# Turning the row factors of a graph-attention kernel on TensorE instead of VectorE, and reordering what stands around it

## The chip, the core and the metric

The kernel runs on one core of one Trainium2 chip. The metric is the device time of one execution in microseconds; the kernel before takes 670.99 us (median of 3 runs, 670.85 to 671.0). A core has five engines that run side by side, each with a queue of its own: TensorE (PE; its weight loads are PEld), VectorE (DVE), ScalarE (ACT), GpSimd (POOL) and SyncE (SP, which issues most of the transfers). They wait for one another through semaphores.

## The reference

For each of 16 graphs with 512 nodes of 384 features, a graph attention layer with 12 heads of 32 features, gated, added to its input, and normalised over the features:

```
h    = einsum('bnd,ade->bane', x, W);  th = tanh(h)
attn = leaky_relu(th @ w_src + (th @ w_dst)^T, 0.2)
attn = softmax(where(adj, attn, -999))
g    = elu(attn @ h + b);  gate = sigmoid(x @ H_w.T + H_b)
out  = layernorm(x + gate * g + (1 - gate) * x)
```

The kernel never forms the scores of a pair of nodes by an exponential of the whole matrix. With s the source score and d the destination score of a node, the weight of an edge is, up to factors that the softmax divides out, `max(v[n], u[m]) * adj`, where v and u are small exponentials, one number per node and head. VectorE makes one such tile of 128 x 512 for each head and each chunk of 128 neighbours, and TensorE multiplies it with the values.

## The kernel before, in words

The 16 graphs (b) are worked one after another in steps. In every step 512 nodes stand in C = 4 chunks (c) of 128 partitions, and the 12 heads in HP = 6 pairs (j). Each engine has its own order of work, written out by hand in a function `step`; the middle twelve of the 16 steps are a loop of two steps. Nothing plans the order at run time: an instruction starts when those ahead of it on its engine are done and its semaphores have come.

Step b does the attention of graph b, and beside it the features, the scores and the gate of graph b + 1 or b, and the elementwise end of graph b - 1.

- VectorE: `edges` (L771 to L790) makes 8 edge tiles `ew` for each pair j (48 a step), into 16 slots. Between them it does what the dictionary `between` says: the head sums (L751), the maxima of the scores (L755, L759), the scores relative to the maximum (L767, L768), the reciprocal and the quotient of a finished pair (L798, L803), the elu (L811), and `turn_v` (L721).
- TensorE: `attend(b, q, j)` multiplies the 8 tiles of a pair (L1022, 16 matmuls), `features` and `gates` are nine matmuls each for a chunk (L930), `transpose_out` turns a pair's output back, four transposes into bank TR (L1030), `max_T` and `max_all` spread the maximum (L960, L964), `means` makes the bias sums.
- ScalarE: `copy_out(b, q, j)` takes a pair's output from the bank OUT to `att_T` (L522), `features` makes the tanh and the copy, `gates` copies, `exps` makes u, v and the factor column of `vals` by five small operations (L487 to L496), `row_sums`, `split` and others do the end of one graph and the preparation of another.
- GpSimd: products for the scores, `values`, and elementwise work; SyncE: loads and stores.

The row factor v is needed with nodes along the free axis and the same on all partitions. ScalarE writes it with nodes on partitions, `v[128, 4, 32]`, of which 12 columns a chunk are used. VectorE turns it in blocks of 32 x 32 (`turn_v`, between edge tiles 1 and 2 of pair 4). SyncE stores it with four DMAs, one for each group of 32 partitions, in the internal array `v_rows`, waits until they have landed, and loads two heads at a time, spread over all partitions, into one of three places of `v_all`. The loads of pairs 0 to 2 of the next graph follow the store in SyncE's queue (`store_v`, `load_v`, `step`).

For the first graph there is no time for the store: `spread_first` spreads v for the first two heads on TensorE (L996), ScalarE copies them to `v_all` (L444), and edge tiles start after that. In the last step (`step_last`) there is no next graph, and ScalarE does the end of graph 14 and of graph 15.

Of the kernel before, what the change touches and what calls it, by code (L numbers as in the profile page):

```python
# [8 lines left out]
ALU = mybir.AluOpType  # L9
# [3 lines left out]
P = 128  # L13
# [6 lines left out]
def gat_layernorm(nc, x, xT, adjT, W, HwT, w_rows, bias, H_b, out):  # L20
# [20 lines left out]
    DVE_SETUP = 13  # L41
    WARM = 12
    VSLOTS = 3
    VB = 32
# [3 lines left out]
    with ctx:  # L48
# [6 lines left out]
        def sem(name):  # L55
# [38 lines left out]
        v = sb("v", [P, C, VB])  # L94
        bias_row = sb("bias_row", [P, E])
        zeros = sb("zeros", [P, P], BF16)
        v_turn = sb("v_turn", [P, C, VB])
# [44 lines left out]
        mean_first_ps = TR[:, 0:H // 4]  # L142
        V_FIRST = [TR, HG[1]]

# [3 lines left out]
            scores mxT_done mxb_done exps_done v_turned vals_done  # L148
# [39 lines left out]
        def _(sp):  # L188
            def before():
# [13 lines left out]
                sp.wait_ge(S["st_v"], 16 * P // VB)  # L203
# [18 lines left out]
            def step(b, q, first, last, ahead=True):  # L222
# [21 lines left out]
                if not last:  # L244
                    store_v(b + 1, 1 - q)
                    sp.wait_ge(S["st_v"], 64 * b + 128)
# [14 lines left out]
        def _(pool):  # L261
            g = nc.gpsimd

            def before():
# [60 lines left out]
            def values(b, q):  # L325
                if not isinstance(b, int) or b:
                    pool.wait_ge(S["add_bias_done"], 16 * b)
                pool.wait_ge(S["exps_done"], NEX * b + 5)
# [96 lines left out]
        def _(act):  # L425
            a = nc.scalar

            def before():
# [12 lines left out]
                exps(0, 0)  # L441
                for k in range(2):
# [6 lines left out]
                a.activation(gate_bias_off, gate_bias_hi, ACT.Copy, scale=low_row[:, 0:1]).then_inc(S["gate_bias_split"], 1)  # L449

# [34 lines left out]
            def exps(b, q):  # L485
                act.wait_ge(S["scores"], NSC * b + 3)
                a.activation(s_pos[:], s_rel[:], ACT.Relu).then_inc(S["exps_done"], 1)  # L487
                act.wait_ge(S["exps_done"], NEX * b + 1)
                act.wait_ge(S["v_turned"], b)
                a.activation(v[:, :, 0:H], s_pos[:], ACT.Exp, scale=ALPHA - 1).then_inc(S["exps_done"], 1)  # L490
                act.wait_ge(S["scores"], NSC * b + 4)
                a.activation(u[:, q], d_rel[:], ACT.Exp, scale=1 - ALPHA).then_inc(S["exps_done"], 1)
                act.wait_ge(S["exps_done"], NEX * b + 2)
                a.activation(s_pos[:], d_rel[:], ACT.Exp, scale=ALPHA).then_inc(S["exps_done"], 1)
                act.wait_ge(S["exps_done"], NEX * b + 4)
                a.activation(vals[:, q, :, :, E], s_pos[:], ACT.Copy, scale=LIFT).then_inc(S["exps_done"], 1)  # L496
# [73 lines left out]
            def step(b, q, first, last, ahead=True):  # L570
                if last:
                    step_last(b, q)
                    return
                features(b + 1, 0)
                if first:
                    out_biases(0, 0)
                    copy_out(b, q, 0)
# [22 lines left out]
                copy_out(b, q, 3)  # L600
                gates(b, 3)
# [71 lines left out]
        def _(dve):  # L673
            ve = nc.vector

            def before():
                ve.memset(d_max_c[:], 0.0).then_inc(S["dve_setup"], 1)
                ve.memset(d_max_r[:], 0.0).then_inc(S["dve_setup"], 1)
                ve.memset(v[:], 0.0).then_inc(S["dve_setup"], 1)
# [4 lines left out]
                dve.wait_ge(S["dve_setup"], 7)  # L684
# [445 lines left out]
```

## Time and profile before

| | before |
|---|---|
| median of 3 runs | 670.99 us |
| the profiled execution, and its span | 670.99 us, 668.9 us |
| granted TensorE clock, mean over the span | 0.994 |
| TensorE matmul busy | 646.2 us, 97% |
| TensorE weight load busy | 366.9 us, 55% |
| VectorE busy | 646.5 us, 97% |
| ScalarE busy | 447.7 us, 67% |
| GpSimd busy | 565.1 us, 84% |

The span is the time from the first to the last instruction of the profiled execution; the 2.1 us between it and the time of the execution lie outside. A busy share says how much of the span an engine was executing, not that it set the pace. The chain of waits is followed back from the last instruction, at each step to what released it. A wait row names the engine and line that waited, what it waited for, the sum, the number of times and the longest. A matmul's end is modelled and its duration holds a latency that overlaps with the next one, so the distance between starts, or a piece of the chain, is what a matmul costs in a row of them.

### The profile page before, as it was taken

To read this page: it belongs to the slowest core of one execution; us is meant where nothing else is said; L and a number is where in the kernel's file an instruction comes from. 1 tells how busy PE (TensorE), PEld (TensorE's weight loads), DVE (VectorE), ACT (ScalarE), POOL (GpSimd) and SP (SyncE) were. 2 spreads that over 40 slices of the span, in tenths; PEclk is the share of its full clock that TensorE was granted. 3 is DMA by queue.
4 is the path that set the end of the run, shared out by engine and by line. 5 is a ranking of instruction groups with operands and counts; after the bars stand their busy time and mean duration, and the time that the engine had idled before them with its cause. 6 is when DMAs were issued, how large, how long until landed. Compare 5 with 4: busy or idle time off the path is not lost.

```text
span 668.9 us, 12479 instructions
## 1 busy us (share of the span) xinstructions
PE 646.2 (97%) x3279; PEld 366.9 (55%) x3279; DVE 646.5 (97%) x1171; ACT 447.7 (67%) x936; POOL 565.1 (84%) x444
## 2 busy tenths in 40 slices
PE   8999999999999999999999999999999999998982
PEld 5554656555565555555555555565656556564530
DVE  7999999999999999999999999999999999999796
ACT  5524558587675867767586775858677585966754
POOL 2536898989989998998989999899989989896482
PEclk9999999999999999999999999999999999999997
DMA  6336558568485766847586585857758485765502
GB/s 205 117 100 196 174 128 235 159 168 243 146 239 139 224 169 164 228 157 233 145 214 180 147 240 144 234 136 202 216 145 227 136 244 140 205 179 146 202 31 95
DMA packets 54715, 117.62 MB, mean 176 GB/s; under 512 B 7074, under 2 KB 32420, under 8 KB 54692
## 3 DMA queue, kind: packets, MB, share of 16 engines
q1 hardware_dynamic: 42180, 81.56, 37.7%
q0 software_dynamic: 4320, 23.59, 18.8%
q10 hardware_dynamic: 8192, 12.19, 5.4%
q8 instruction: 11, 0.18, 0.1%
q14 instruction: 12, 0.10, 0.0%
HBM read 104.35 MB, written 12.98 MB: 175 GB/s over the span
## 4 chain that ended last, share of the span: by engine, by line
PE 80%; ACT 9%; DVE 5%; issue 3%; DMA 1%; POOL 1%; ACTq 0%; SPq 0%; POOLq 0%; DVEq 0%
PE out_T L1022 43%; PE hg L930 30%; PE tr L1030 6%; ACT xT_hi L460 3%; ACT scratch L550 3%; DVE ew L789 2%; ACT att_T L522 2%; DVE sd L751 1%; DMA xT_in<-in_xT 1%; DVE th_w L736 1%; PE hg L960 1%; PE hg L964 0%; ACT scratch L557 0%; POOL th_w L296 0%; DVE hb_sum L725 0%
## 5 line engine op out<-in xcount | busy, mean ns | idle before, releaser
L789 DVE SCALAR_TENSOR_TENSOR ew<-v_all,u,adj 128x512 f32<-128x512 f32 x768 | 524.8, 727 | 1.9 <-DMA v_all<-v_rows 0.9
L1022 PE MATMUL out_T<-ew,vals 128*64 128x512 f32 x1536 | 356.4, 599 | 0.0
L1022 PEld LDWEIGHTS out_T<-ew,vals 128*64 128x64 f32 x1536 | 105.2, 136 | 186.9 <-issue 146.7
L296 POOL TENSOR_TENSOR th_w<-th,score_w 128x768 f32<-128x768 f32 x58 | 127.9, 2206 | 23.4 <-DVE th_w L736 10.2
L522 ACT ACTIVATE att_T<-out_T,out_bias 128x512 f32<-128x512 f32 x96 | 66.1, 689 | 105.1 <-PE out_T L1022 104.7
L930 PE MATMUL hg<-w_hi,xT_hi 128*128 128x384 f32 x384 | 99.5, 367 | 2.7 <-ACT xT_hi L460 1.5
L930 PEld LDWEIGHTS hg<-w_hi,xT_hi 128*128 128x128 f32 x384 | 61.7, 191 | 52.8 <-issue 50.7
L930 PE MATMUL hg<-w_lo,xT_hi 128*128 128x384 f32 x384 | 88.6, 338 | 0.0
L930 PE MATMUL hg<-w_hi,xT_lo 128*128 128x384 f32 x384 | 87.7, 335 | 0.0
L930 PEld LDWEIGHTS hg<-w_lo,xT_hi 128*128 128x128 f32 x384 | 69.5, 188 | 0.0
L930 PEld LDWEIGHTS hg<-w_hi,xT_lo 128*128 128x128 f32 x384 | 68.9, 188 | 0.0
L333 POOL TENSOR_TENSOR vals<-h_sb,vals 128x384 f32<-128x384 f32 x64 | 53.2, 864 | 16.0 <-ACT vals L496 16.0
L1030 PE MATMUL tr<-ident,att_T 128*128 128x128 f32 x384 | 59.8, 278 | 6.6 <-ACT att_T L522 4.8
L339 POOL TENSOR_TENSOR ex<-ex,x_plus 128x1536 f32<-128x1536 f32 x15 | 56.5, 3765 | 7.8 <-ACT x_plus L527 7.8
L302 POOL TENSOR_TENSOR th_w<-th_w 128x384 f32<-128x384 f32 x58 | 58.7, 1013 | 4.5
L307 POOL TENSOR_TENSOR xT_lo<-xT_in,xT_hi 128x384 fp32r<-128x384 f32 x60 | 58.4, 1007 | 0.0
L468 ACT ACTIVATE th<-hg 128x384 f32<-128x384 f32 x64 | 31.1, 487 | 38.4 <-PE hg L930 25.2
L1030 PEld LDWEIGHTS tr<-ident,att_T 128*128 128x128 f32 x384 | 45.3, 144 | 17.4 <-ACT att_T L522 13.4
L347 POOL TENSOR_TENSOR y<-x_in,ex 128x1536 f32<-128x1536 f32 x15 | 52.0, 3469 | 2.8 <-POOL ex L344 2.0
L344 POOL TENSOR_TENSOR ex<-gate,ex 128x1536 f32<-128x1536 f32 x15 | 52.4, 3491 | 1.4
L477 ACT ACTIVATE gate_tanh<-hg 128x384 f32<-128x384 f32 x60 | 27.9, 489 | 34.3 <-PE hg L930 33.0
L803 DVE TENSOR_TENSOR att<-tr,rden 128x256 f32<-128x256 f32 x96 | 39.3, 410 | 0.0
(116 smaller groups left out, 681.4 us busy)
## 6 DMA issues: line engine op xcount, KB each, us to landing
v_all<-v_rows SPq DMA_DIRECT2D x95, 512.0 KB, 4.7
xT_in<-in_xT SPq DMA_DIRECT2D x16, 768.0 KB, 9.3
h_sb<-in_bias POOLq DMA_DIRECT2D x15, 768.0 KB, 6.6
x_in<-in_x SPq DMA_DIRECT2D x15, 768.0 KB, 4.6
gate_tanh<-in_H_b POOLq DMA_DIRECT2D x15, 768.0 KB, 9.5
out<-y ACTq DMA_DIRECT2D x15, 768.0 KB, 3.8
adj_in<-in_adjT SPq DMA_DIRECT2D x16, 256.0 KB, 9.5
v_rows<-v_turn SPq DMA_DIRECT2D x64, 6.0 KB
```

What stands on the lines that cost most here:

```text
L296: g.tensor_tensor(th_w[:, c % 2], th[:, c].unsqueeze(1).broadcast_to([P, 2, D]), score_w[:], ALU.mult).then_inc(S["thw_done"], 1)
L302: g.tensor_tensor(t[:, :, 0:E // 2], t[:, :, 0:E // 2], t[:, :, E // 2:E], ALU.add).then_inc(S["thh_done"], 1)
L307: g.tensor_tensor(xT_lo[:, q, :, n], xT_in[:, :, n], xT_hi[:, q, :, n].bitcast(F32), ALU.subtract).then_inc(S["xlo_done"], 1)
L333: g.tensor_tensor(o[:, :, 0:E], h_sb[:, c].rearrange("p (h e) -> p h e", e=E), o[:, :, E:E + 1].broadcast_to([P, H, E]), ALU.mult).then_in ...
L339: g.tensor_tensor(ex[:], ex[:], x_plus1[:], ALU.subtract).then_inc(S["mixed"], 1)
L344: g.tensor_tensor(ex[:], gate[:], ex[:], ALU.mult).then_inc(S["mixed"], 1)
L347: g.tensor_tensor(y[:], x_in[:], ex[:], ALU.add).then_inc(S["mixed"], 1)
L522: a.activation(att_T[:, j % 2], OUT[:], ACT.Identity, bias=out_bias[:, q, j:j + 1]).then_inc(S["outT_copied"], 1)
L789: ve.scalar_tensor_tensor(out=ew[:, (2 * C * j + i) % SLOTS, :], in0=v_all[:, j % VSLOTS, k], scalar=u[:, q, c, h:h + 1], in1=ADJ[c][:], o ...
L930: last = te.matmul(o, l, r, start=(i == 0), stop=(i == len(mms) - 1))
L1022: te.matmul(OUT[VW * k:VW * k + VW, :], vals[:, q, c, h, :], ew[:, t % SLOTS, :], start=(c == 0), stop=(c == C - 1)).then_inc(S["ew_free"], 1)
L1030: last = te.transpose(TR[:, c * P:(c + 1) * P], att_T[:, j % 2, c * P:(c + 1) * P], ident[:])
```

## The change

The diff does the following.

- `v` is now [128, 4, 12]. TensorE turns it: `transpose_v` makes four transposes into the first 12 partitions of bank HG[0], which wait for all five operations of `exps`; ScalarE's `copy_vT` copies the 12 x 512 result to `v_T`, and one DMA stores it. `turn_v` on VectorE, its 128 x 128 operation, goes. In a step TensorE does `transpose_v(b + 1)` between `attend(b, q, 3)` and `gates(b, q, 3)`, ScalarE does `copy_vT` between `copy_out(b, q, 3)` and `gates(b, 3)`.
- `exps` works in another order: the destination's exponentials first, the source's last; VectorE makes `d_rel` before `s_rel`.
- Before the first step: TensorE does `transpose_v(0)` before `spread_first` and `means_first` after it in place of six warm-up matmuls; VectorE sums the rows (L725, L727) before the first edge tile and not after the eighth; ScalarE makes the output biases before the step; GpSimd splits two chunks of the second graph before `values`. In the first step ScalarE's `copy_out(0)` stands ahead of the features.
- In the last step ScalarE does `x_forms(b - 1)` and `normalise(b - 2)` before `copy_out(b, q, 0)`, not after `gates_last(b, 0)`.

```diff
-                sp.wait_ge(S["st_v"], 16 * P // VB)
+                sp.wait_ge(S["st_v"], 16)
             def store_v(b, q):
-                sp.wait_ge(S["v_turned"], b + 1)
-                for g in range(P // VB):
-                    rows = v_rows[q].rearrange("h (c g k) -> g h c k", g=P // VB, k=VB)[g]
-                    sp.dma_start(rows, v_turn[VB * g:VB * g + H]).then_inc(S["st_v"], 16)
+                sp.wait_ge(S["vT_done"], b + 1)
+                sp.dma_start(v_rows[q], v_T[:]).then_inc(S["st_v"], 16)
...
                 pool.wait_ge(S["pool_setup"], SETUP)
+                pool.wait_ge(S["scores"], 1)
+                for c in range(2):
+                    split_low(1, 1, c)
                 pool.wait_ge(S["dve_setup"], DVE_SETUP)
                 values(0, 0)
-                for c in range(C):
+                for c in range(2, C):
                     split_low(1, 1, c)
...
                 exps(0, 0)
+                copy_vT(0, 0)
...
+                out_biases(0, 0)
...
             def exps(b, q):
                 act.wait_ge(S["scores"], NSC * b + 3)
+                a.activation(s_pos[:], d_rel[:], ACT.Exp, scale=ALPHA).then_inc(S["exps_done"], 1)
+                act.wait_ge(S["exps_done"], NEX * b + 1)
+                a.activation(vals[:, q, :, :, E], s_pos[:], ACT.Copy, scale=LIFT).then_inc(S["exps_done"], 1)
+                a.activation(u[:, q], d_rel[:], ACT.Exp, scale=1 - ALPHA).then_inc(S["exps_done"], 1)
+                act.wait_ge(S["scores"], NSC * b + 4)
+                act.wait_ge(S["exps_done"], NEX * b + 2)
                 a.activation(s_pos[:], s_rel[:], ACT.Relu).then_inc(S["exps_done"], 1)
...
+                a.activation(v[:], s_pos[:], ACT.Exp, scale=ALPHA - 1).then_inc(S["exps_done"], 1)
+
+            def copy_vT(b, q):
+                act.wait_ge(S["vtp_done"], b + 1)
+                act.wait_ge(S["st_v"], 16 * b)
+                a.activation(v_T[:], vtp, ACT.Copy).then_inc(S["vT_done"], 1)
...
                 copy_out(b, q, 3)
+                if not last:
+                    copy_vT(b + 1, 1 - q)
                 gates(b, 3)
...
             def step_last(b, q):
                 elu_exp(b - 1, 1 - q)
                 gate_quarter(b - 1)
+                x_forms(b - 1)
+                normalise(b - 2)
                 copy_out(b, q, 0)
                 gates_last(b, 0)
-                x_forms(b - 1)
-                normalise(b - 2)
...
-                turn_v(0)
-            def turn_v(b):
-                dve.wait_ge(S["exps_done"], NEX * b + 2)
-                dve.wait_ge(S["st_v"], 64 * b)
-                ve.transpose(v_turn[:].rearrange("p c k -> p (c k)"), v[:].rearrange("p c k -> p (c k)")).then_inc(S["v_turned"], 1)
-            def rows_first():
                 dve.wait_ge(S["bias_first"], C)
                 ve.tensor_tensor(hb_sum[:], h_sb[:, 0:2], h_sb[:, 2:4], ALU.add).then_inc(S["rows_first"], 1)
...
+                transpose_v(0)
                 spread_first()
-                warm_up(WARM // 2)
+                means_first()
...
+            def transpose_v(b):
+                pe.wait_ge(S["exps_done"], NEX * b + NEX)
+                for c in range(C):
+                    last = te.transpose(vtp[:, c * P:(c + 1) * P], v[:, c], ident[:])
+                last.then_inc(S["vtp_done"], 1)
...
                 attend(b, q, 3)
 
+                if not last:
+                    transpose_v(b + 1)
                 gates(b, q, 3, last)
```

## Rows read from the trace of the kernel before

**Rows 1.** The page: span, busy time by engine, and the chain by engine.

```profile
span 668.9 us, 12479 instructions
PE 646.2 (97%) x3279; PEld 366.9 (55%) x3279; DVE 646.5 (97%) x1171; ACT 447.7 (67%) x936; POOL 565.1 (84%) x444
PE 80%; ACT 9%; DVE 5%; issue 3%; DMA 1%; POOL 1%; ACTq 0%; SPq 0%; POOLq 0%; DVEq 0%
```

**Rows 2.** Busy time of each engine in one middle step, 298.70 to 337.95.

```profile
core 0: us, PE busy (x) PEld busy (x) DVE busy (x) ACT busy (x) POOL busy (x), PEclk, DMA share, GB/s
298.70:337.95 39.25, 39.12 (x204) 22.40 (x203) 38.79 (x71) 27.92 (x60) 36.91 (x29) 1.00 0.67 187
```

**Rows 3.** The chain of waits inside that step: start us, us, what.

```profile
321.03 3.58 PE out_T L1022 x16
324.62 0.26 PE hg L960
324.88 1.57 PE hg L930 x9
...
330.64 1.78 PE hg L930 x9
...
334.95 1.58 ACT xT_hi L460 x4
```

**Rows 4.** Waits of VectorE from 60 to 618 us: total, times, longest.

```profile
DVE rden L798 <- PE tr L1030: 4.7, 12, 0.5
```

**Rows 5.** VectorE in order of time, the step's `turn_v`: start, duration, idle before.

```profile
329.91 0.29 DVE L721 STREAM_TRANSPOSE v_turn<-v 128x128 f32<-128x128 f32 x1
```

**Rows 6.** ScalarE in order of time, the last of `exps` to `gates(3)`.

```profile
328.34 0.28 ACT L496 ACTIVATE vals<-s_pos 128x48 f32<-128x48 f32 x1
330.79 0.69 ACT L522 ACTIVATE att_T<-out_T,out_bias 128x512 f32<-128x512 f32 x1 [2.16 <-PE out_T L1022]
332.44 0.49 ACT L477 ACTIVATE gate_tanh<-hg 128x384 f32<-128x384 f32 x1 [0.97 <-PE hg L930]
```

**Rows 7.** SyncE's queue in order of time, the same step: store and loads of v.

```profile
330.91 3.23 SPq L211 DMA_DIRECT2D v_rows<-v_turn  x4
335.95 4.59 SPq L215 DMA_DIRECT2D v_all<-v_rows  x3
```

**Rows 8.** The chain of waits before the first edge tile: TensorE's spread.

```profile
20.52 0.89 PE tr L996 x8
```

**Rows 9.** ScalarE, VectorE and TensorE in order of time, start of the program.

```profile
20.37 0.29 ACT L496 ACTIVATE vals<-s_pos 128x48 f32<-128x48 f32 x1
22.34 0.60 ACT L444 ACTIVATE v_all<-hg 128x512 f32<-128x512 f32 x1 [0.30 <-PE hg L996]
...
22.26 5.41 DVE L789 SCALAR_TENSOR_TENSOR ew<-v_all,u,adj 128x512 f32<-128x512 f32 x8 [0.60 <-ACT v_all L444]
27.59 1.66 DVE L725 TENSOR_TENSOR hb_sum<-h_sb 128x768 f32<-128x768 f32 x1
29.28 1.25 DVE L727 TENSOR_TENSOR hb_tot<-hb_sum 128x384 f32<-128x384 f32 x1
...
28.73 0.81 PE L930 MATMUL hg<-w_hi,xT_hi 128*128 128x384 f32 x3
44.17 4.96 PE L1022 MATMUL out_T<-ew,vals 128*64 128x512 f32 x16
```

**Rows 10.** ScalarE, TensorE and VectorE in order of time, in the last step.

```profile
624.42 0.67 ACT L522 ACTIVATE att_T<-out_T,out_bias 128x512 f32<-128x512 f32 x1
625.36 1.58 ACT L527 ACTIVATE x_plus<-x_in,plus 128x1536 f32<-128x1536 f32 x1
626.83 2.49 ACT L563 ACTIVATE y<-y,shift,rstd 128x384 f32<-128x384 f32 x4
629.35 0.39 ACTq L568 DMA_DIRECT2D out<-y  x1
...
625.87 0.60 PE L1030 MATMUL tr<-ident,att_T 128*128 128x128 f32 x4
...
635.49 0.21 DVE L798 RECIPROCAL rden<-tr 128x8 f32<-128x8 f32 x1 [3.63 <-PE tr L1030]
```

More of the change, by code:

```diff
@@ L40, in gat_layernorm @@
     SETUP = 12
-    DVE_SETUP = 13
+    DVE_SETUP = 12
     WARM = 12
     VSLOTS = 3
-    VB = 32
     assert N == 512 and H * E == D and B % 2 == 0
@@ L93, in gat_layernorm @@
         s_pos = sb("s_pos", [P, C, H])
-        v = sb("v", [P, C, VB])
+        v = sb("v", [P, C, H])
         bias_row = sb("bias_row", [P, E])
         zeros = sb("zeros", [P, P], BF16)
-        v_turn = sb("v_turn", [P, C, VB])
+        v_T = sb("v_T", [H, N])
         v_all = sb("v_all", [P, VSLOTS, 2, N])
@@ L141, in gat_layernorm @@
         mean_ps = HG[1][:, D:D + H // 4]
-        mean_first_ps = TR[:, 0:H // 4]
+        mean_first_ps = HG[0][:, D:D + H // 4]
         V_FIRST = [TR, HG[1]]
+        vtp = HG[0][0:H, :]
         names = """st_last ld_w ld_wg ld_cols ld_hb ld_xT ld_x ld_adj st_y st_v ld_v0 ld_v1 ld_v2 ld_b bias_first rows_first spread_first spread_copied
@@ L147, in gat_layernorm @@
             w_hi_done w_lo_done xhi_done xlo_done h_done th_done thw_done thh_done sd_done hcopy_done g_done gate_done add_gate_bias tanh_done add_bias_done hb_sum_done hm_done
-            scores mxT_done mxb_done exps_done v_turned vals_done
+            scores mxT_done mxb_done exps_done vtp_done vT_done vals_done
             ew_ready ew_free outT_copied tr_done inv_done att_done
@@ L245, in step @@
                     store_v(b + 1, 1 - q)
-                    sp.wait_ge(S["st_v"], 64 * b + 128)
+                    sp.wait_ge(S["st_v"], 16 * b + 32)
                     for j in range(VSLOTS):
@@ L327, in values @@
                     pool.wait_ge(S["add_bias_done"], 16 * b)
-                pool.wait_ge(S["exps_done"], NEX * b + 5)
+                pool.wait_ge(S["exps_done"], NEX * b + 2)
                 for c in range(C):
@@ L573, in step @@
                     return
+                if first:
+                    copy_out(b, q, 0)
                 features(b + 1, 0)
-                if first:
-                    out_biases(0, 0)
-                    copy_out(b, q, 0)
                 if not first:
@@ L683, in before @@
                 ve.memset(low_row[:], 0.0).then_inc(S["dve_setup"], 1)
-                dve.wait_ge(S["dve_setup"], 7)
+                dve.wait_ge(S["dve_setup"], 6)
                 for k in range(2):
@@ L766, in relative @@
                     dve.wait_ge(S["mxb_done"], b + 1)
+                    ve.tensor_tensor(d_rel[:], sd[:, 1], m, ALU.subtract).then_inc(S["scores"], 1)
                     ve.tensor_tensor(s_rel[:], sd[:, 0], m, ALU.add).then_inc(S["scores"], 1)
[L768 removed]
                 return [relative]
@@ L823, in step @@
                     if j == 0 and first:
-                        between[8] = [rows_first, gate_low]
+                        between[8] = [gate_low]
                     if j == 1 and first:
@@ L834, in step @@
                         between[7] = scores_rel(b + 1)
-                    if j == 4 and not last:
-                        between[2] = [lambda: turn_v(b + 1)]
                     if j:
@@ L894, in before @@
                 te.sem_inc(S["ew_free"], SLOTS)
-                pe.wait_ge(S["dve_setup"], 4)
+                pe.wait_ge(S["dve_setup"], 3)
                 warm_up(WARM + 2)
@@ L906, in before @@
                 warm_up(WARM // 2)
+                transpose_v(0)
                 spread_first()
-                warm_up(WARM // 2)
+                means_first()
             def warm_up(n):
                 for _ in range(n):
-                    te.matmul(OUT[:], zeros[:], zeros[:].unsqueeze(1).broadcast_to([P, C, P]), start=True, stop=True)
+                    te.matmul(TR[:], zeros[:], zeros[:].unsqueeze(1).broadcast_to([P, C, P]), start=True, stop=True)
             def products(bank, q, c, col, extra, waits={}):
@@ L942, in features @@
                 pe.wait_ge(S["xlo_done"], C * b + c + 1)
-                if c == 0:
-                    pe.wait_ge(S["scores"], NSC * b)
-                elif c == 1 and isinstance(b, int) and b == 1:
-                    pe.wait_ge(S["spread_copied"], 2)
+                if c == 0 and isinstance(b, int) and b == 1:
+                    pe.wait_ge(S["out_bias_done"], 4)
+                elif c == 0:
+                    pe.wait_ge(S["vT_done"], b)
                 elif c == 1:
@@ L1001, in means_first @@
                 pe.wait_ge(S["rows_first"], 2)
-                pe.wait_ge(S["spread_copied"], 1)
+                pe.wait_ge(S["vT_done"], 1)
                 for i in range(H // 4):
```

12 lines of the change are left out of this document (removed).

## The prediction

> **What bounds the kernel now.** I read the page first, then the chain of waits, the waits of single engines, and engines in order of time in one middle step, at the start and at the end. The page doesn't decide it: TensorE and VectorE are both busy for 97% of the span [rows 1]. One middle step lasts 39.25 us, with TensorE busy for 39.12 and VectorE for 38.79 of it [rows 2]. Three things tell them apart. The chain of waits lies on TensorE for 80% and on VectorE for 5% [rows 1]. In a middle step its pieces on TensorE follow one another without a gap: 16 matmuls of a pair in 3.58 us, 0.224 each, then nine for a gate chunk in 1.57 to 1.78 us [rows 3]; VectorE needs 0.68 us a tile (5.41 us for 8 [rows 9]), so eight tiles take longer than their matmuls, and a pair whose matmuls run at 0.224 us wasn't waiting for tiles. And it is VectorE that waits: between 60 and 618 us for the transposes of the last pair, in 12 steps, 4.7 us together, 0.4 us a step [rows 4]. So TensorE sets the pace of the middle steps and VectorE has about 0.4 us a step to spare. What is put on TensorE's queue costs time, and what is taken from VectorE's gives none.
>
> A page of the Trainium skill speaks against this reading. Perfetto Trace Analysis, section Identifying the Most-Contended Engine, says that matmul busy time is a poor measure, that TensorE's headroom is to be judged by how busy its weight loads are, and that occupancy is fair for VectorE. Here weight loads are at 55% and VectorE at 97%, so by that rule VectorE would be the engine to relieve; what follows from it is the first rival.
>
> The profiled execution took 670.99 us, which is also the median of the runs; its span is 668.9 us, and I leave the 2.1 us around it as they are. All sums stand on 670.99.
>
> **The middle steps.** The change adds `transpose_v` for graphs 1 to 15 in 15 steps: four transposes each between a pair and a gate chunk on TensorE. The trace has this operation on other data: transposes and spreads with the identity of 128 columns as the moving operand. Eight of the latter take 0.89 us in the chain, 0.111 each [rows 8], so four are 0.44. Some of it comes back: nine matmuls straight after a pair cost 1.78 us and behind one transpose only 1.57, so that one transpose plus nine is 1.83 against 1.78 without it [rows 3]. The first transpose costs 0.05 and three more 0.33, in all 0.38 us a step. Bounds: 0.2 if narrow weights (12 columns) load so fast that more of it overlaps, 0.60 if it stands alone, as four transposes measure from first start to last end [rows 10]. I take 0.38, since the row with one transpose in just such a place is the nearest. 15 x 0.38 = **+5.7 us** (3.0 to 9.0).
>
> TensorE: Matmul & The Clock Gate in the Trainium skill, section Part 4: PE-mode transpose, gives about 275 ns for one transpose inside a kernel. An estimate from that page alone would be 4 x 0.275 x 15 = 16.5 us; the rows above show starts 0.111 us apart, so the trace doesn't bear out that figure as a cost in a row of them.
>
> Does the added wait stall? `transpose_v` waits for the fifth of `exps`, done at 328.62, while TensorE comes to it at 330.64 after the pair [rows 3, 6]: 2.0 us to spare. The new order of `exps` keeps five operations. Behind it on TensorE are the gate chunk and everything after, so a late `exps` would be paid one to one.
>
> ScalarE gets `copy_vT`, 12 x 512 from PSUM; the nearest are the copies of 128 x 512 at 0.60 [rows 9]. It would run from about 331.4, after the 0.69 us copy of the pair, to 332.0, inside the 0.97 us for which ScalarE idles before the gate copy at 332.44 [rows 6], and that copy itself comes 0.38 later. Hidden, with 0.4 us and the shift to spare; without that cover it costs up to 0.6 a step, since the chain goes on from the gate copy over ScalarE's row sums and splits [rows 3]. That detour shifts with TensorE and absorbs nothing.
>
> SyncE: now the turn is done at 330.20 [rows 5], four issues run from 330.91 to 334.14, and the first load goes at 335.95, 1.8 us behind the last [rows 7]. After: `v_T` at 332.0, one issue of 0.8, the same 1.8 to land: the load goes at about 334.7, 1.2 earlier. 0 us, and if one store landed 2 us later it would begin to delay pair 0's tiles. VectorE loses 0.29 us a step [rows 5], which comes out as a longer wait for the transposes: 0.4 + 0.29 + 0.38, about 1.1 us a step. `features(0)` now waits for `vT_done` of the step before, 9 us old by then: 0. GpSimd's `values` may start earlier, but stands behind other work in its queue: 0.
>
> **The start.** v is complete at 20.66 [rows 9], where before only two operations were needed (about 0.7 us less); the four transposes add 0.4, the 16 spread matmuls 1.8. `copy_vT` fits while they run. The second spread copy then runs about 23.1 to 23.7 against 22.34 to 22.94 [rows 9], so edge tiles could start 0.75 us later. VectorE meanwhile does the two row sums, which start at 21.4 and take between 1.5 us (half as long per column as here, if GpSimd doesn't disturb them) and the 2.9 us of rows 9, so it is free at 22.9 to 24.3. The first eight tiles run 0.75 to 1.9 us later, but the 2.9 us behind them are gone: VectorE gains 1.0 to 2.1 us. TensorE can't use all of it. Its features of graph 1 follow the first pair, so start 0.8 to 1.9 us later than 28.73, and lose the means (0.8); by the third pair, which now takes 4.96 us in place of 3.58 because it waits for tiles [rows 3, 9], there are 1.4 us for VectorE's gain. What is left at that place is 0.5 to 1.6 us. I take **-1.0 us**; bounds -2.1 and +0.5, the latter if the first pair's features come late enough to hold VectorE.
>
> **The last step.** `x_forms` and `normalise` run 625.36 to 629.32, 3.96 us, with a store's issue of 0.39 behind them [rows 10]. They are put ahead of `copy_out(0)` (624.42 to 625.09), which TensorE's transposes need at 625.87: 0.78 us of slack. So these transposes, and the gate chunk and second pair behind them, come 3.96 + 0.39 - 0.78 = 3.6 us later, 3.2 without the issue. No cover: ScalarE's idle time lies later, and VectorE already waits 3.63 us for TensorE at 635.49 [rows 10], from where it makes the rest of the tiles at its own pace, so the delay goes to the end. GpSimd's work on graph 14 starts a microsecond earlier, which the end doesn't need. **+3.5 us** (3.2 to 4.3).
>
> Sum: 670.99 + 5.7 - 1.0 + 3.5 = **679.2 us**, 1.2% slower.
>
> **Rivals.**
> 1. VectorE sets the pace, and TensorE has room. For: equal busy shares, modelled matmul ends. Against: the 0.4 us wait of VectorE each step [rows 4] and the rate of 0.224. It decides for the other side if TensorE has over 0.38 us to spare in each step. Then the turn's 0.29 us is gained 15 times (-4.4), the start gives -1.0, and, with TensorE loose, its delay in the last step is caught up while VectorE makes the remaining tiles: 665.6 us, faster. This is what the Trainium skill's rule would give.
> 2. TensorE has just so much room that its transposes are free, but the order at the end is paid: 670.99 + 0 - 1.0 + 3.5 = 673.5 us. For: only the busy shares; against, the gapless chain [rows 3].
> 3. The added work stalls: the transposes cost their full 0.60 and `copy_vT` sticks out by 0.3 a step, since it needs a round trip TensorE to ScalarE ahead of the gate copy: 15 x 0.9 = 13.5, in sum 687 us. For: ScalarE's detour is on the chain [rows 3]; against: its 0.97 us of idle [rows 6].
> 4. The last step absorbs its delay, all else as forecast: 675.7 us. For: two engines idle there; against: TensorE's chain and the 3.63 us wait.
>
> **How the numbers follow.** Forecast 0.64, rival 1 0.08, rival 2 0.07, rival 3 0.09, rival 4 0.12. The range goes from 673.5, which takes in rivals 2 and 4, to 684.5 (high ends of the transposes' and the last step's bounds together, 670.99 + 9.0 + 4.3 + 0.2). A measurement of this kernel can tell 0.2%, 1.3 us. Faster than that: 0.07, rival 1 but for a part that ends nearer. Rival 1 with the end paid would be 669.1, just outside; within: 0.04, for what lies between it and rival 2. Slower 0.89.
>
> **What would show it.** Right: a middle step of 39.6 us; the row of the new transposes with 60 of them; VectorE's wait at L798 about 1.1 us a step and its busy time down by 4.7 us (16 x 0.29) to 642; ScalarE's wait ahead of the gate copy still there behind `copy_vT`; in the last step the transposes of pair 0 about 3.6 us after the gate chunk ahead of them, with ScalarE as releaser; the first steady TensorE stretch about 1 us earlier than 51.4. Wrong: steps of 39.25 or less, VectorE's wait gone, or a TensorE gap ahead of the new transposes.

## The result, and the profile after

The changed kernel takes 681.7 us (median of 4 runs, 680.98 to 682.39) against 670.97 before; the ratio is 1.0161, 95% interval 1.0143 to 1.0178. It is 1.6% slower. The profiled execution took 681.0 us, its span is 679.2, 10.3 us more than before.

The page of the changed kernel: span, busy time by engine, and the chain by engine, as in [rows 1].

```profile
span 679.2 us, 12546 instructions
PE 650.5 (96%) x3337; PEld 370.7 (55%) x3337; DVE 646.2 (95%) x1154; ACT 455.9 (67%) x952; POOL 565.9 (83%) x444
PE 77%; ACT 10%; DVE 8%; issue 3%; DMA 1%; ACTq 0%; POOL 0%; SPq 0%; POOLq 0%; DVEq 0%
```

TensorE has 58 more matmuls and 4.3 us more work. VectorE lost its 16 turns (4.7 us by their rows) and is yet busy as long as before, less 0.3 us: a turn's row overlaps with its neighbours, so a middle step is busy for only 0.14 us less (38.65 against 38.79 [rows 2]), and four additions at the start take 1.9 us more. Where the 10.3 us are is read best from when TensorE starts a pair (16 matmuls of `out_T`) in both traces, since everything passes through there:

| stretch | before | after | difference |
|---|---|---|---|
| start to pair 3 of the first step | 51.84 | 52.99 | +1.15 |
| from there 14 steps on | 550.04 | 553.72 | +3.68 |
| to pair 0 of the last step | 18.55 | 18.86 | +0.31 |
| pair 0 to pair 1 of the last step | 7.74 | 12.94 | +5.20 |
| to the end of the span | 40.73 | 40.69 | -0.04 |

So nearly four tenths of it are in the middle steps (3.68 + 0.31), half between two pairs of the last step, and the start costs where a gain was forecast.

**A middle step.** Busy time of each engine in one middle step of the changed kernel, from pair 5 to pair 5, with the columns of [rows 2]:

```profile
301.52:341.05 39.53, 39.40 (x207) 22.50 (x209) 38.65 (x70) 28.39 (x61) 36.92 (x29) 1.00 0.66 189
```

Its chain of waits around the new transposes (L1008); compare [rows 3], where the gate chunk follows the pair at once:

```profile
329.79 3.58 PE out_T L1025 x16
333.38 0.54 PE hg L1008 x4
333.91 1.58 PE hg L928 x9
...
338.03 1.58 ACT xT_hi L463 x4
```

The four transposes take 0.54 us and the chunk behind them 1.58 in place of 1.78: 0.34 us more. From the start of pair 3 to that of pair 4 it is 6.13 us (335.85 - 329.72) where it was 5.79 (332.77 - 326.98). The cost is the same in every step but the first: from pair 3 to pair 3 of the next step the changed kernel takes 39.54 or 39.62 us where the kernel before takes 39.24 or 39.31, 0.30 more on the mean of 13 distances; only the first distance is shorter, 39.35 against 39.58. VectorE pays it as waiting, as [rows 4] showed on a smaller scale; here is the same wait, 60 to 618 us:

```profile
DVE rden L797 <- PE tr L1033: 11.2, 14, 0.9
```

ScalarE in order of time in that step, as in [rows 6], with the copy of v between the copy of the pair and the gate copy:

```profile
333.53 0.69 ACT L530 ACTIVATE att_T<-out_T,out_bias 128x512 f32<-128x512 f32 x1 [2.14 <-PE out_T L1025]
334.12 0.57 ACT L504 ACTIVATE v_T<-hg 12x512 f32<-12x512 f32 x1
335.52 0.49 ACT L480 ACTIVATE gate_tanh<-hg 128x384 f32<-128x384 f32 x1 [0.83 <-PE hg L928]
```

The copy ends at 334.69 and ScalarE still idles 0.83 us for TensorE behind it: hidden. So is the store, which SyncE issues at 334.71:

```profile
334.71 0.31 SPq L209 DMA_DIRECT2D v_rows<-v_T  x1
337.95 0.80 SPq L213 DMA_DIRECT2D v_all<-v_rows  x2
```

The loads go 3.24 us behind the start of one store's issue. Counted from the start of pair 3, they go 8.2 us behind it (337.95 - 329.72), where they went 9.0 behind it before (335.95 - 326.98).

**The start.** VectorE in order of time, with the answers to [rows 9]:

```profile
19.69 3.81 DVE L722 TENSOR_TENSOR h_sb<-h_sb,bias_row 128x384 f32<-128x384 f32 x4
23.53 1.49 DVE L724 TENSOR_TENSOR hb_sum<-h_sb 128x768 f32<-128x768 f32 x1
25.06 1.09 DVE L726 TENSOR_TENSOR hb_tot<-hb_sum 128x384 f32<-128x384 f32 x1
26.07 5.34 DVE L788 SCALAR_TENSOR_TENSOR ew<-v_all,u,adj 128x512 f32<-128x512 f32 x8
```

Four bias additions take 3.81 us; before, four took 1.95. GpSimd in the same time, in the changed kernel (its early splits, then `values`):

```profile
18.41 1.95 POOL L308 TENSOR_TENSOR xT_lo<-xT_in,xT_hi 128x384 fp32r<-128x384 f32 x2 [13.51 <-DVE d_max_c L754]
20.95 4.79 POOL L334 TENSOR_TENSOR vals<-h_sb,vals 128x384 f32<-128x384 f32 x4 [0.58 <-ACT v L499]
```

and in the kernel before, where it does nothing until `values`:

```profile
20.90 3.69 POOL L333 TENSOR_TENSOR vals<-h_sb,vals 128x384 f32<-128x384 f32 x4 [16.02 <-ACT vals L496]
```

`values` doesn't start earlier. Taken one by one, the first addition of the changed kernel, beside the splits, takes 1.09 us, the second 0.55, and the last two, beside `values`, 1.20 each; before, each of the four takes 0.55, and the last begins as `values` does. The first tile starts at 26.07 and not at 22.26, and with the 2.9 us of sums gone from behind the eighth tile, VectorE is later by about one microsecond.

That is not all that the start can cost. Two runs further below have the same start code, and in their executions the first tile starts no later, at 25.90 (the last step's order put back) and 25.70 (TensorE kept busy in the last step), but pair 3 only at 53.86 and 54.09, 2.0 and 2.3 us later than before and not 1.15. Between 28 and 32 us the granted clock was 0.50 in both of them and 0.72 in the execution above, behind the same 2.84 us in which TensorE waits for the row sums. The second of them:

```profile
28.00:32.00 4.00, 4.00 (x12) 1.71 (x10) 4.00 (x6) 0.00 (x0) 0.55 (x1) 0.50 0.69 244
```

From the first tile to pair 3 it is 26.92 us above, and 27.96 and 28.39 in these two; it is 26.93 in the run with GpSimd's splits put back, whose clock was 1.00 in that stretch, behind 2.30 us of idle TensorE. So VectorE's work at the start costs about 1 us, and what TensorE's clock adds lies between nothing and 1.5 us, by the execution.

**The last step.** ScalarE and TensorE in order of time, with the answers to [rows 10]:

```profile
629.58 1.57 ACT L535 ACTIVATE x_plus<-x_in,plus 128x1536 f32<-128x1536 f32 x1
631.05 2.49 ACT L571 ACTIVATE y<-y,shift,rstd 128x384 f32<-128x384 f32 x4
633.57 0.39 ACTq L576 DMA_DIRECT2D out<-y  x1
634.08 0.69 ACT L530 ACTIVATE att_T<-out_T,out_bias 128x512 f32<-128x512 f32 x1 [0.54 <-ACT y L571]
...
634.82 1.12 PE L1033 MATMUL tr<-ident,att_T 128*128 128x128 f32 x4 [3.64 <-ACT att_T L530]
635.59 1.31 PE L928 MATMUL hg<-w_hi,xT_hi 128*128 128x384 f32 x3
```

TensorE waits 3.64 us for the copy of pair 0. And then it is slow: four transposes in 1.12 us (0.60 in [rows 10]), three matmuls in 1.31 (0.78 elsewhere). The busy view of 634 to 640 us gives the reason in its third column from the right:

```profile
634.00:640.00 6.00, 5.18 (x22) 4.07 (x24) 4.02 (x8) 1.07 (x2) 5.78 (x3) 0.72 0.57 203
```

The granted clock was 0.72 of full in this stretch, at the lower of its two levels (1.2 GHz) for part of it, behind the 3.6 us of idle TensorE; in the same place before there is no idle time, and the clock is 1.00:

```profile
623.00:630.00 7.00, 7.00 (x40) 4.71 (x38) 7.00 (x13) 6.32 (x8) 2.92 (x1) 1.00 0.26 91
```

The 5.20 us can be taken apart by the rows. The transposes start 9.25 us behind pair 0 (634.82 - 625.57) where they started 5.44 behind it (625.87 - 620.43): 3.81 us of delay. From them to pair 1 it is 3.69 us in place of 2.30: 1.39 us, the clock's part.

### The profile page after: what moved, and what is told of

The parts are those of the page before. It is cut to its first block, busy times and chain, and to the rows that moved or that the text cites. A ratio compares the mean times of both kernels' runs of the same rounds, so it can differ in the third digit from the quotient of the medians.

```text
span 679.2 us, 12546 instructions
## 1 busy us (share of the span) xinstructions
PE 650.5 (96%) x3337; PEld 370.7 (55%) x3337; DVE 646.2 (95%) x1154; ACT 455.9 (67%) x952; POOL 565.9 (83%) x444
## 4 chain that ended last, share of the span: by engine, by line
PE 77%; ACT 10%; DVE 8%; issue 3%; DMA 1%; ACTq 0%; POOL 0%; SPq 0%; POOLq 0%; DVEq 0%
PE out_T L1025 41%; PE hg L928 28%; PE tr L1033 6%; DVE ew L788 4%; ACT xT_hi L463 3%; ACT scratch L558 3%; ACT att_T L530 2%; PE hg L1008 1%; DMA xT_in<-in_xT 1%; DVE sd L750 1%; PE hg L958 1%; DVE h_sb L722 1%; DVE th_w L735 1%; DVE att L802 0%; ACT y L571 0%
## 5 line engine op out<-in xcount | busy, mean ns | idle before, releaser
L1033 PE MATMUL tr<-ident,att_T 128*128 128x128 f32 x384 | 60.4, 280 | 10.3 <-ACT att_T L530 8.4
L308 POOL TENSOR_TENSOR xT_lo<-xT_in,xT_hi 128x384 fp32r<-128x384 f32 x60 | 58.8, 1011 | 13.5 <-DVE d_max_c L754 13.5
L797 DVE RECIPROCAL rden<-tr 128x8 f32<-128x8 f32 x96 | 19.1, 199 | 22.0 <-PE tr L1033 21.4
```

The source lines that it names most:

```text
L308: g.tensor_tensor(xT_lo[:, q, :, n], xT_in[:, :, n], xT_hi[:, q, :, n].bitcast(F32), ALU.subtract).then_inc(S["xlo_done"], 1)
L1033: last = te.transpose(TR[:, c * P:(c + 1) * P], att_T[:, j % 2, c * P:(c + 1) * P], ident[:])
```

## The experiments

All were timed against the kernel before, whose medians were 670.96 to 671.07 in these comparisons. The theory: TensorE sets the middle steps, the start loses by what VectorE does ahead of the first tile, the last step by ScalarE's order and the clock behind it. The rivals are the prediction's and those named with each run.

**The last step's order alone, on the kernel before.**

```diff
                 gate_quarter(b - 1)
+                x_forms(b - 1)
+                normalise(b - 2)
                 copy_out(b, q, 0)
                 gates_last(b, 0)
-                x_forms(b - 1)
-                normalise(b - 2)
```

> The kernel before with only the last step's new order (x_forms and normalise ahead of copy_out(0)). Theory: the delay of TensorE's transposes in the last step goes to the end in full, and the idle time costs some granted clock on top, as in the trace of the changed kernel, where the first to the second pair of the last step take 12.94 us in place of 7.74: +5.2 us, 676.2. Rival (the prediction's rival 4): the last step absorbs it, 671. Second rival: the delay alone counts and the fall of the clock comes from somewhere else in the changed kernel: +3.7, 674.7.

Measured 677.52 us (677.29 to 677.75), ratio 1.0096 [1.0081, 1.0112]: +6.5 us. The whole delay goes to the end, and rival 4 falls. The second rival, the delay without the clock (+3.7), falls too. The time is longer than the theory's +5.2, and the trace says why: the idle time is 3.94 us here, and the clock stayed down for longer behind it, 0.52 of full over six microseconds:

```profile
629.91 1.11 PE L1030 MATMUL tr<-ident,att_T 128*128 128x128 f32 x4 [3.94 <-ACT att_T L522]
```

and the busy view of these six microseconds:

```profile
629.00:635.00 6.00, 5.09 (x18) 4.15 (x20) 3.94 (x8) 1.07 (x2) 5.78 (x3) 0.52 0.54 197
```

Pair 0 to pair 1 takes 13.8 us (620.37 to 634.16). By the rows that is 4.1 us of delay and 1.95 of clock. So the order costs 6.0 to 6.5 alone and 5.2 in the changed kernel's trace. The clock's part isn't a fixed sum: in three more runs with this order and 3.64 us of idle (those on the start, below), pair 0 to pair 1 takes 12.48, 13.01 and 13.50 us.

**The changed kernel with the last step's order put back** (the same lines, reversed).

> The changed kernel with only the last step's order put back. Theory: the parts add, so 5.2 us less than the changed kernel's 681.7: 676.5; from its first to its second pair the last step takes 7.7 us again at full clock. Rival: the parts hide one another, for instance because the longer middle steps leave ScalarE time, and less than 2 us comes back: over 679.5.

Measured 676.69 us (675.97 to 677.17): 5.0 us come back of 681.7. Pair 0 to pair 1 is 7.71 us again. The parts add. What is left over the kernel before, 5.7 us, is the middle steps' 4.0 and the start (2.0 in this execution).

**TensorE's transposes alone, on the kernel before.** Nothing else of the change but their wait for `exps`; the result is thrown away.

```diff
+            def transpose_v(b):
+                pe.wait_ge(S["exps_done"], NEX * b + NEX)
+                for c in range(C):
+                    te.transpose(HG[0][0:H, c * P:(c + 1) * P], v[:, c, 0:H], ident[:])
...
                 attend(b, q, 3)
 
+                if not last:
+                    transpose_v(b + 1)
                 gates(b, q, 3, last)
```

> The kernel before with four transposes of v added on TensorE in each of 15 steps, at the place of the change; VectorE's turn, the store and the orders stay, and nobody reads what these transposes write. Theory: TensorE sets the pace of the middle steps, so they cost 0.27 us a step, as the changed kernel's period shows (4.0 us in all): 675.0, with VectorE's wait for the transposes of the last pair about 0.3 us a step longer. Rival: TensorE has room, and the longer steps of the changed kernel come from its wait for exps or from copy_vT on ScalarE: under 671.7.

Measured 675.63 us (675.54 to 675.84), ratio 1.0068 [1.0054, 1.0082]: +4.7 us, 0.31 a step (pair 3 of the first step to pair 3 fourteen steps on: 554.44 us against 550.04, 4.40 / 14). The rival falls: neither ScalarE's copy nor the new store is in this kernel, and the wait for `exps`, which is, stalls nothing. The last of `exps` is done at 330.54, 1.9 us before the transposes start, and they show no idle time ahead of them:

```profile
330.25 0.29 ACT L496 ACTIVATE vals<-s_pos 128x48 f32<-128x48 f32 x1
332.48 0.60 PE L1011 MATMUL hg<-ident,v 128*12 128x128 f32 x4
```

On the mean of the same 14 distances the changed kernel's steps are 0.26 us longer, not 0.31. A third of the difference (0.24 of 0.72 us) is the first distance, 39.35 against 39.59; in the other 13 it is 0.30 against 0.34 a step, and where that 0.04 went is open.

**VectorE's turn twice, on the kernel before.**

```diff
+                ve.transpose(v_spare[:].rearrange("p c k -> p (c k)"), v[:].rearrange("p c k -> p (c k)"))
                 ve.transpose(v_turn[:].rearrange("p c k -> p (c k)"), v[:].rearrange("p c k -> p (c k)")).then_inc(S["v_turned"], 1)
```

> The kernel before with VectorE's turn of v done twice in every step (the second time into a tile that nobody reads): 0.23 to 0.29 us more on VectorE a step. Theory: VectorE has about 0.4 us a step to spare, so almost nothing: 671.0 to 671.7, and its wait for the transposes of the last pair falls from 0.4 to about 0.1 us a step. Rival (the prediction's rival 1): VectorE sets the pace and the time rises by 15 x 0.23 = 3.5 us or more: 674.5.

Measured 671.35 us (671.08 to 671.63), ratio 1.0004 [0.9995, 1.0013]: no change that can be told. Its wait of VectorE in the same stretch as [rows 4]:

```profile
DVE rden L800 <- PE tr L1032: 3.0, 10, 0.4
```

The wait fell from 4.7 to 3.0 us, as it does when added work eats slack, though not to the expected 0.1 us a step but to 0.2. By starts a second turn takes 0.20 us and not 0.29 (the turn at 330.49, the next tile at 330.69), 3.2 us in 16 steps; from pair 3 of the first step to pair 3 fourteen steps on it is 550.24 us, 0.20 more. Rival 1, which asks for 3 us or more, is gone, by the experiment as by the result: the turn on VectorE was free.

**The start, three ways, from the changed kernel.** First GpSimd's early splits put back:

```diff
-                pool.wait_ge(S["scores"], 1)
-                for c in range(2):
-                    split_low(1, 1, c)
                 pool.wait_ge(S["dve_setup"], DVE_SETUP)
                 values(0, 0)
-                for c in range(2, C):
+                for c in range(C):
                     split_low(1, 1, c)
```

> The changed kernel with only GpSimd's two early splits put back behind its values. Theory: they run beside VectorE's four bias additions, which took 3.81 us in the changed kernel's trace and 1.95 in the trace of before, because both engines work on tensors at the same time; without them the additions take 2 to 3 us, the first tile starts 0.8 to 1.8 us earlier and the kernel ends as much earlier: 680.3 +- 0.6. Rival: the values, which now come earlier too, take the place of the splits and slow the additions as much: 681.7, nothing back.

Measured 680.86 us (680.54 to 682.04): -0.8 on the medians, with ranges that overlap. In the trace the first tile starts at 25.32, 0.4 to 0.75 us earlier than in the three executions of the changed start, and pair 3 of the first step at 52.25; since these three lie 1.1 us apart at pair 3, the first tile is the better measure. The additions still take 3.27 us: without the splits `values` starts at 20.34 (with the change it waits for two operations of `exps` and no longer for all five), and the last two additions run beside it. Both theories have a part, and the two causes aren't a sum: without the splits the earlier `values` makes 1.3 us of the 1.9, and the splits alone, with `values` at its old place, make all of it (the run with the early splits alone, below). In the changed kernel the splits push the last two additions under `values`.

Then the row sums back behind the eighth tile (two places of the edit):

```diff
-                    between[8] = [gate_low]
+                    between[8] = [rows_first, gate_low]
...
                 spread_first()
-                means_first()
+                warm_up(WARM // 2)
```

> The changed kernel with only the row sums put back behind the eighth tile, and with them the means behind the first feature chunk, the output biases behind ScalarE's first feature and the last six warm-up matmuls. Theory: VectorE has no idle time in which the sums could hide, so its work is the same in another order and the time stays: 681.7 +- 0.5, but TensorE no longer idles for 2.84 us before the first pair and its granted clock doesn't fall there. Rival: the sums ahead of the first tile are what costs (2.6 us), and they are hidden when they stand behind it: 679.5 or less.

Measured 679.42 us (678.01 to 681.96): -2.3 on the medians, and the theory misses (the change's means ahead of the first pair, the biases and ScalarE's first features go back with the sums, as the expectation says); pair 3 stands at 51.25, 1.74 to 2.84 earlier than in the three executions of the changed start and 0.6 earlier than before. VectorE in order of time shows what it overlooked:

```profile
28.43 0.95 DVE L726 TENSOR_TENSOR hb_sum<-h_sb 128x768 f32<-128x768 f32 x1
29.41 0.56 DVE L728 TENSOR_TENSOR hb_tot<-hb_sum 128x384 f32<-128x384 f32 x1
```

The same two sums take 1.5 us here and 2.6 in the changed kernel: at 28 us GpSimd is done with its tensors (at 27.65), at 23.5 it isn't. That is 1.1 us of the 1.74; how the rest divides among the other things that moved back is open. The work was not "the same in another order", because its price depends on what GpSimd does beside it. The clock part of the theory holds: 1.00 from 24 to 32 us, and 0.85 and 0.72 in the two halves of that time in the changed kernel, where TensorE had idled 2.84 us for the sums.

Busy view of the changed kernel in these two stretches, the clock third from the right:

```profile
24.00:28.00 4.00, 1.80 (x9) 1.42 (x10) 3.97 (x5) 2.74 (x7) 4.00 (x5) 0.85 0.79 248
28.00:32.00 4.00, 4.00 (x16) 1.77 (x12) 4.00 (x7) 0.00 (x0) 0.92 (x1) 0.72 0.67 218
```

Then both edits together:

> The changed kernel with both, so that only the transposes and the order of exps are new at the start. Theory: VectorE's additions take about 2 us again and the first tile starts 0.7 us later than before; the third pair of the first step stands within 0.7 us of the trace of before (51.84), so the whole kernel takes 1.15 - 0.5 = 0.6 to 1.5 us less than the changed one: 680.6. Rival: the start's price is in the transposes and the copy of v and stays: 681.7.

Measured 680.94 us (679.93 to 681.21), with pair 3 at 51.81, where it was before (51.84): 1.2 us back at that place, and the rival that all of it stays falls. But the additions take 3.27 us and not the expected 2, and the first tile starts at 23.16, 0.9 us later than before, behind a wait of 0.36 us for ScalarE's spread copy. The sums behind it make up for that, with 2.0 us in place of 2.9. Without the early splits GpSimd works until 29.1 us, so the first sum takes 1.46 us and not 0.95, and pair 3 comes later than with the row sums alone put back (51.25). In time it gives 0.8, with ranges that just overlap; its profiled execution had the clock down for longer in the last step (pair 0 to pair 1: 13.5 us).

**Keeping TensorE busy in the last step's gap, in the changed kernel.**

```diff
                 gates(b, q, 1, True)
+                pe.wait_ge(S["att_done"], HP * b)
+                warm_up(15)
                 transpose_out(b, 0)
```

> The changed kernel with 15 matmuls of zeros in the last step on TensorE, where it waits 3.64 us for ScalarE's copy (they write the bank that is overwritten next, and nobody reads them). Theory: the fall of the granted clock behind that wait costs 1.4 us of the 5.2; if TensorE isn't idle there, the four transposes and the gate chunk behind them run at full clock: 680.3, and from the first to the second pair 11.5 us in place of 12.94. Rival: those matmuls are slow for another reason, and the time stays or grows: 681.7 or more.

Measured 680.2 us (679.54 to 680.84), 1.5 less than the changed kernel, with ranges that don't overlap, and pair 0 to pair 1 in 11.58 us. (The span of its profiled execution is only 0.2 us shorter, since that one has the later start, pair 3 at 54.09.) The transposes behind the gap, which still has to be waited out:

```profile
636.01 0.66 PE L1033 MATMUL tr<-ident,att_T 128*128 128x128 f32 x4 [0.39 <-ACT att_T L530]
```

0.66 us in place of 1.12. The transposes start 9.25 us behind pair 0, as in the changed kernel, and from them to pair 1 it is 2.33 us, as before (2.30). The 5.2 us are 3.8 of delay and 1.4 of clock, and the rival falls.

**Less on TensorE: the means in one pass, on the kernel before.** The row totals and the weights are of type fp32r, and each matmul has two equal columns.

```diff
-        hb_tot = sb("hb_tot", [P, 2, D])
+        hb_tot = sb("hb_tot", [P, 2, D], F32R)
-        mean_w = sb("mean_w", [P, 1])
+        mean_w = sb("mean_w", [P, 2], F32R)
...
```

> The kernel before with the means on TensorE in one pass: the row totals and their weights in the type fp32r, so that three matmuls stand where six did (they took 0.83 us a step). Nothing of the change is in it; it is the transposes' experiment turned round. Theory: TensorE sets the pace, and VectorE follows 0.4 us a step behind. Taking 0.4 us from TensorE shortens the step until VectorE is the bound: 0.3 to 0.4 us x 15 = 4.5 to 6 us less, 665 to 666.5, and VectorE's wait for the transposes of the last pair nearly gone. Rival: another wait, ScalarE's row sums and splits on the chain or the landing of v, takes its place at once, and less than 2 us is gained: over 669.

Measured 670.85 us (670.79 to 670.96), ratio 0.9998 [0.9989, 1.0007]: nothing, and the theory in this form is wrong. TensorE in order of time:

```profile
332.78 3.65 PE L1022 MATMUL out_T<-ew,vals 128*64 128x512 f32 x16
336.36 0.49 PE L987 MATMUL hg<-mean_w,hb_tot 128*128 128x2 f32 x3
337.33 0.66 PE L1030 MATMUL tr<-ident,att_T 128*128 128x128 f32 x4 [0.47 <-ACT att_T L522]
```

The means are done earlier, and TensorE waits 0.47 us for ScalarE's copy of pair 4; the next pair starts at 337.91, to the hundredth where it did. Between the end of gate chunk 3 and that copy the step's chain is not TensorE's but ScalarE's: gate copy, row sums, splits, copy. TensorE's pair 4 and means lie beside it. The new transposes stand ahead of the gate chunk that starts this detour, and so they are paid. Whether a shorter detour on ScalarE would shorten the step, no run here tests.

**The last step moved the other way, on the kernel before.**

```diff
                 gates_last(b, 0)
                 x_forms(b - 1)
+                gates_last(b, 1)
                 normalise(b - 2)
                 copy_out(b, q, 1)
-                gates_last(b, 1)
...
+                transpose_out(b, 1)
                 gates(b, q, 3, True)
-                transpose_out(b, 1)
                 attend(b, q, 2)
```

> The kernel before with the last step's orders moved the other way: ScalarE copies gate chunk 1 before normalise and before copy_out(1), and TensorE transposes pair 1 before gate chunk 3. In the trace of before TensorE waits 1.19 us for that gate copy and VectorE 3.63 us for those transposes. Theory: the last step is one chain from TensorE through ScalarE to VectorE, so VectorE goes on about 2 us earlier: 669.0. Rival: what is behind (ScalarE's later copies, TensorE's pairs) holds the end where it is: 671.0.

Measured 668.72 us (668.68 to 668.87), ratio 0.9966 [0.9952, 0.9979]: 2.3 us faster than the kernel before, and the fastest version. The rival falls; which of the two moves gives it was not tried. VectorE's wait of 3.63 us in [rows 10] is 1.44:

```profile
633.23 0.21 DVE L798 RECIPROCAL rden<-tr 128x8 f32<-128x8 f32 x1 [1.44 <-PE tr L1030]
```

**The early splits alone, on the kernel before** (the lines of the first diff on the start, the other way round: two chunks after `scores`, the other two behind `values`).

> The kernel before with only the change's two early splits on GpSimd. Theory: they disturb VectorE's bias additions (about 0.5 to 1 us longer) but are then out of the way of the row sums and the first tiles, where those took 2.9 us beside GpSimd and 1.5 without; with the sums behind the first pair the changed kernel's start was 0.6 us earlier than before. So 670.4, and the third pair of the first step at 51.2. Rival: early splits only cost: 671.5.

Measured 671.46 us (671.23 to 672.32), ratio 1.0007 [0.9998, 1.0016]. The theory misses: in time no change can be told, and in the trace pair 3 stands at 52.44, 0.6 later than before. The rival fits. This run also shows what the splits do to the four additions when nothing else is changed:

```profile
19.44 3.81 DVE L717 TENSOR_TENSOR h_sb<-h_sb,bias_row 128x384 f32<-128x384 f32 x4
```

**Means in one pass, the last step the other way, and the early splits together.**

> The kernel before with all three: means in one pass, the last step's orders moved the other way, two early splits. Theory: the parts lie in different stretches and add: 665.7 - 2 - 0.6 = about 663. Rival: where VectorE has become the bound, they hide one another: over 665.

Measured 669.38 us (668.95 to 669.94), ratio 0.9975 [0.9965, 0.9986]. Since means give nothing and the splits cost 0.5, only the last step is left: 670.97 + 0 - 2.3 + 0.5 = 669.2. The parts add; the expected 663 is missed, and the rival's "over 665" met without its reason, because two of the parts weren't worth what was expected.

## Why the prediction was right where it was, and wrong where it was not

The forecast was 679.2 us in 673.5 to 684.5, slower; it came to 681.7. That the sum was off by only 2.5 us is in part luck: in the profiled execution the middle term was 1.7 us too high, the start 2.2 and the last step 1.7 too low.

- **What bounds it.** Right in the main: the transposes alone cost 4.7 us, a second turn on VectorE costs nothing. One sentence of the prediction went too far, that what is put on TensorE's queue costs time: the means in one pass show 0.4 us of TensorE's queue, behind the gate chunk, that cost none. The prediction itself had said that the chain makes a detour over ScalarE there [rows 3]; it didn't say that TensorE's own work beside the detour is off the path. The Trainium skill's rule on the most-contended engine (Perfetto Trace Analysis, section Identifying the Most-Contended Engine), which would have given rival 1, is contradicted by these runs: weight loads at 55% busy, and yet TensorE's place in the chain decides.
- **The middle steps**, +5.7 forecast, +4.0 measured in the changed kernel and 4.7 alone. The mechanism was right, the size four tenths too high. The four transposes took 0.54 (0.26 + 0.33 = 0.59 had been the sum before the part that comes back), the chunk behind them gave back 0.20, net 0.34, and 0.04 more came back elsewhere in the step; the first step gave back 0.23 more. With 12 columns their weight loads take 87 ns each against 145 for those of `transpose_out`; that this is what makes them shorter is not shown.
- **No stall, copy and store hidden.** Right: 0.83 us of idle left behind the copy. One store took about 1.1 us longer to land than assumed, from 335.02 to 337.95, so the loads went 0.7 us earlier and not 1.2; it cost nothing. VectorE's wait came to 0.8 us a step, not 1.1, and its busy time to 646.2 us, not 642. The turn's row of 0.29 us overlaps with the next tile's, which starts 0.23 us behind it (330.14 - 329.91), and the 4.7 us of wait before, seen in 12 steps, are 0.34 a step over all 14: 0.34 + 0.23 + 0.27 = 0.84.
- **The start**, -1.0 forecast with bounds -2.1 and +0.5; +1.15 measured, and 2.0 and 2.3 in two more executions. This step failed, its bounds too, and the sign. It took the four bias additions at their old 1.95 us, and asked only of the row sums whether GpSimd would disturb them. The change brings GpSimd's splits forward, beside the first addition, and the last two then run beside `values`: 3.81 us, and 3.81 too when the splits alone are moved. And nothing was asked of TensorE's clock here either, behind the 2.84 us in which it waits for the row sums. Both parts undone put pair 3 back to 51.81.
- **The last step**, +3.5 forecast with bounds 3.2 and 4.3; +5.2 measured. The delay, 3.6 us from the rows, was nearly right (3.8 by the rows and by the run that keeps TensorE busy). What was left out is the clock: an idle time of 3.6 us on TensorE was forecast, and nothing was asked of what follows it. 1.4 us.
- **The rivals.** 1, 2 and 4 are excluded by the runs on turn, transposes and last step; of 3 neither the full price nor the sticking out appeared (0.34 us net, and 0.83 us of idle behind the copy).

The runs of the changed kernel lie 1.4 us apart, those of the kernel before 0.15 (0.8 at most in the later comparisons). Each run's mean granted clock goes with its time: 0.991 at 680.98, 0.985 at 682.11 and 682.39. It now has two idle times on TensorE, at the start and in the last step, behind which the clock falls for a stretch that differs from run to run.

## What to carry to other kernels

With two engines both busy for 97%, busy shares don't say which one to relieve: look for who waits at the same place in every step, and test it by doubling one suspect. Then look where on the chain the place is: 0.4 us of one engine's queue was paid ahead of a detour over another engine and free beside it. Work brought forward into a busy stretch has to be priced together with what GpSimd and VectorE do there at the same time, and every idle time that an order opens on TensorE has to be priced with the matmuls that follow it.

## What the runs showed of the hardware that was not expected

- VectorE's additions with two inputs in SBUF take 0.55 us for 384 columns by themselves and up to 1.20 us while GpSimd works on tensors too (four in 1.95 against 3.81 us, also when nothing but GpSimd's splits is moved), the sums of 768 and 384 columns 0.95 and 0.56 against 1.49 and 1.09. The Trainium skill, Perfetto Trace Analysis, section Optimizing Scalar/DVE Operations, says that GpSimd and VectorE share a read port of SBUF so that moving work between them may not help. The slower additions fit that, though no trace shows a port; here it was moving work in time that ran into it.
- After 3.6 to 3.9 us without a matmul, TensorE's granted clock went to the lower level, and stayed there for longer in one execution than in another: six microseconds behind the gap had 0.72 of full clock in the changed kernel and 0.52 with the last step's order alone. Behind 2.84 us without one at the start, four microseconds had 0.72 in one execution and 0.50 in another of the same code.
